# Expert bias kept on two partitions instead of 128, and the first four expert weights loaded earlier

### What does this kernel compute?

```python
x = layernorm(x + attention(x, W_Q, W_K, W_V, W_O))        # x: (8, 1024, 512)
logits = einsum('bsd,ed->bse', x, router_w) + router_b
probs = softmax(logits)
weights, top1 = max(probs), argmax(probs)
y_all = einsum('bsd,eod->bseo', x, expert_w) + expert_b    # only the top1 expert's row is used
x = layernorm(x + y_all[top1] * weights)
```

### Which lines change?

The bias buffer becomes 2 partitions high, and `pick_bias` becomes the first two rows of `neg_max`, a buffer of 32 partitions that attention used before. GpSimd no longer zeroes `bias` and the lower rows of `pick_bias`, and the semaphore `bias_clear` goes. The bias matmul so contracts over 2 rows and not over 128. GpSimd's constants wait for the last DMA out of `neg_max` instead of the last score maxima and the last use of `probs`. SyncE moves the bias into place before it waits for the constants, once the router's logits are done. In the last batch it issues the loads of experts 0 to 3 as soon as the last projections of unit 3 are done, ahead of the load of W_O, and not spread over unit 2.

```diff
-        with ..., nc.sbuf_tensor("bias", [P, EXPERTS * D], F32R) as bias:
+        with ..., nc.sbuf_tensor("bias", [2, EXPERTS * D], F32R) as bias:
...
-        with nc.sbuf_tensor("pick_bias", [P, P], F32R) as pick_bias:
-            pass
...
+        pick_bias = neg_max[0:2, :]
...
                 if last:
                     for i in range(2):
                         wait_job(sp, b, proj_full, ("p", UNITS - 1, 2 + i))
+                    for e in range(RAWS):
+                        load_expert(e)
                 scored(sp, b, GROUPS * 2)
                 sp.dma_start(q_st[WO_SET]..., w_vo[1]).then_inc(wo_in.sem, 16)
-                if last:
-                    for e in range(RAWS):
-                        scored(sp, b, GROUPS * 2 + 1 + 2 * e)
-                        load_expert(e)
...
             load_expert(EXPERTS - 1)
+            sp.wait_ge(logits_done.sem, logits_done.at(BATCHES, 0))
+            sp.wait_ge(bias_low, 1)
+            sp.dma_start(bias.rearrange("a (e n) -> a e n", n=D).bitcast(F32), bias_parts.bitcast(F32)).then_inc(bias_in, 16)
             sp.wait_ge(plan_consts, 1)
-            sp.wait_ge(bias_clear, 1)
-            sp.wait_ge(bias_low, 1)
-            sp.dma_start(bias[0:2, :].rearrange("a (e n) -> a e n", n=D).bitcast(F32), bias_parts.bitcast(F32))\
-                .then_inc(bias_in, 16)
...
             def plan_constants(b):
                 wait_job(pool, b, proj_free, ("o", ROWT - 2))
                 wait_job(pool, b, proj_free, ("o", ROWT - 1))
-                pool.wait_ge(max_free.sem, max_free.at(b, UNITS * MTILES))
-                weighed(pool, b, UNITS * GROUPS)
-                nc.gpsimd.memset(pick_bias[:, :].bitcast(F32), 0.0).then_inc(pool_step, 1)
-                pool.wait_ge(pool_step, 1)
-                done = 1
-                for ins in (nc.gpsimd.memset(pick_bias[0:2, :].bitcast(F32), 1.0),
-                            nc.gpsimd.memset(bias[:, 2 * BANK:].bitcast(F32), 0.0),
+                pool.wait_ge(neg_in.sem, neg_in.at(b, 16 * UNITS))
+                done = 0
+                for ins in (nc.gpsimd.memset(pick_bias.bitcast(F32), 1.0),
                             nc.gpsimd.memset(pad[:, 0:ID_COL], 0.0),
...
-                pool.wait_ge(logits_done.sem, logits_done.at(b, ROWT))
-                nc.gpsimd.memset(bias[:, 0:2 * BANK].bitcast(F32), 0.0).then_inc(bias_clear, 1)
...
-                    nc.tensor.matmul(expert_ps[s][:, :], pick_bias[:, :], bias[:, bass.ds(e * D, D)], start=True, stop=False)
+                    nc.tensor.matmul(expert_ps[s][:, :], pick_bias, bias[:, bass.ds(e * D, D)], start=True, stop=False)
```

More of the change, by code:

```diff
@@ L180, in layer @@
         q_st[1] = stack("q_stack1")
-        with nc.sbuf_tensor("last_weight", [P, 2 * KT * D], F32), nc.sbuf_tensor("bias", [P, EXPERTS * D], F32R) as bias:
+        with nc.sbuf_tensor("last_weight", [P, 2 * KT * D], F32), nc.sbuf_tensor("bias", [2, EXPERTS * D], F32R) as bias:
             pass
@@ L331, in layer @@
         plan_consts = sem("plan_consts")
-        bias_clear = sem("bias_clear")
         pool_step = sem("pool_step")
```

### What did one profiled run look like?

One profiled execution on the slowest core, in us unless ns is written; L12 is line 12 of the kernel. 1 busy time (PEld: TensorE's weight loads), 2 busy tenths in 40 slices (PEclk: granted clock), 3 DMA queues, 4 the chain that ended last, 5 costly groups with the idle time before them and its releaser, 6 DMA issues.

```text
span 2471.1 us, 41903 instructions
## 1 busy us (share of the span) xinstructions
PE 2314.3 (94%) x14080; PEld 1480.7 (60%) x14081; DVE 1458.7 (59%) x3929; ACT 1026.8 (42%) x2112; POOL 868.5 (35%) x1525
## 2 busy tenths in 40 slices
PE   1999999999999999999999999999999999949998
PEld 1754575547654775467555755476546654538887
DVE  2577366745755376646673666447753677466665
ACT  2245424452346334542455244623453245533333
POOL 2332324332423332323333242324233331336665
PEclk9999999999999999999999999999999999969999
DMA  8533144323632253215331453235321534234543
GB/s 294 164 82 97 63 119 144 103 70 86 179 78 95 75 176 80 91 52 166 106 106 61 110 155 103 68 87 167 81 104 47 152 93 139 73 113 147 154 149 120
DMA packets 131298, 281.07 MB, mean 114 GB/s; under 512 B 33096, under 2 KB 42320, under 8 KB 128818
## 3 DMA queue, kind: packets, MB, share of 16 engines
q1 hardware_dynamic: 102114, 210.76, 28.9%
q0 software_dynamic: 27472, 67.49, 9.2%
q10 hardware_dynamic: 1536, 0.53, 0.1%
HBM read 133.04 MB, written 46.48 MB: 73 GB/s over the span
## 4 chain that ended last, share of the span: by engine, by line
PE 79%; DVE 6%; SPq 5%; ACT 3%; DMA 2%; issue 2%; POOL 1%; POOLq 0%; ACTq 0%; DVEq 0%
PE y_ps L1359 12%; PE proj L1270 10%; PE den_ps L1359 10%; PE score L1339 10%; PE maxp L1327 8%; PE proj L1382 5%; PE proj L1283 5%; SPq L519 4%; PE maxp L1523 4%; PE score L1523 4%; PE proj L1327 3%; PE maxp L1339 2%; ACT probs L890 2%; PE score L1382 2%; DVE tile_max L1014 2%
## 5 line engine op out<-in xcount | busy, mean ns | idle before, releaser
L890 ACT ACTIVATE probs<-score 128x512 f32<-128x512 f32 (+3 forms) x1216 | 562.8, 493 | 547.8 <-PE score L1339 517.6
L726 POOL TENSOR_SCALAR_AFFINE_SELECT probs<-probs 128x256 f32<-128x256 f32 x512 | 218.1, 430 | 704.4 <-ACT probs L890 701.5
L1019 DVE CUSTOM_DVE_ANT_0 maxp<-maxp,mask_qk 128x384 f32<-128x384 f32 (+3 forms) x696 | 323.7, 506 | 219.9 <-PE maxp L1327 207.0
L1339 PE MATMUL score<-q_stack,k_stack 97*128 97x512 f32 (+2 forms) x1216 | 426.1, 373 | 24.1 <-ACT probs L890 22.6
L1270 PE MATMUL proj<-xt,w_qk 128*128 128x512 f32 x1284 | 363.2, 399 | 54.1 <-DMA w_qk<-w_qk_parts 53.8
L1327 PE MATMUL maxp<-k_stack,q_stack 96*128 96x512 f32 (+2 forms) x1024 | 330.2, 366 | 14.5 <-DMA k_stack<-parts 4.7
L1359 PE MATMUL y_ps<-probs,v 128*32 128x512 f32 (+3 forms) x3072 | 327.3, 498 | 12.1 <-DVE rows L1044 11.9
L1359 PE MATMUL den_ps<-probs,ones_f 128*32 128x512 f32 (+3 forms) x3072 | 319.0, 486 | 0.0
L1339 PEld LDWEIGHTS score<-q_stack,k_stack 97*128 97x128 f32 x1216 | 224.4, 189 | 141.4 <-ACT probs L890 95.6
L1270 PEld LDWEIGHTS proj<-xt,w_qk 128*128 128x128 f32 x1284 | 237.8, 190 | 110.5 <-DMA w_qk<-w_qk_parts 51.3
L1327 PEld LDWEIGHTS maxp<-k_stack,q_stack 96*128 96x128 f32 x1024 | 181.2, 189 | 140.5 <-DVE tile_max L1019 47.5
(11 more groups left out here) (164 smaller groups left out, 3165.9 us busy)
## 6 DMA issues: line engine op xcount, KB each, us to landing
w_qk<-w_qk_parts SPq DMA_DIRECT2D x64, 512.0 KB
q_stack<-w_vo_parts SPq DMA_DIRECT2D x16, 2048.0 KB, 8.1
q_stack<-parts SPq DMA_DIRECT2D x512, 64.0 KB
k_stack<-parts SPq DMA_DIRECT2D x512, 64.0 KB
rows<-dispatched SPq DMA_DIRECT2D x75, 257.0 KB
xt_raw<-x_t SPq DMA_DIRECT2D x32, 512.0 KB, 9.4
q_stack<-parts POOLq DMA_DIRECT2D x256, 64.0 KB, 2.3
k_stack<-parts POOLq DMA_DIRECT2D x256, 64.0 KB, 2.3
```

Of the source, the lines that this page charges most:

```text
L726: nc.gpsimd.affine_select(out=block, in_=block, compare_op=ALU.is_ge, fill=0.0, base=0, pattern=[[0, 2], [1, P]], channel_multiplier=-1)\
L890: nc.scalar.activation(probs[:, 4 * (n % PROBS) + h, c:BANK], score_bank(u, 4 * j + h)[:, c:BANK], ACT.Exp, scale=SCALE).then_inc(exp_done ...
L1019: top = nc.vector.tensor_tensor_reduce(out=tile, in0=tile, in1=mask_qk[:, BANK - cols:BANK], scale=1.0, scalar=-3.0e38, op0=ALU.add, op1=A ...
L1339: nc.tensor.matmul(score_bank(u, i)[:, c0:BANK], k_st[u % SETS][0:3 * DH + 1, h, kb * P:(kb + 1) * P], q_st[u % SETS][0:3 * DH + 1, h, t * ...
```

### What were the times without the change?

| what | value |
|---|---|
| time, median of 3 runs | 2469.95 us (2469.03 to 2472.89) |
| profiled execution, its own time | 2472.89 us |
| its span | 2471.1 us |
| PE busy | 2314.3 us (94%) |
| DVE busy | 1458.7 us (59%) |
| ACT busy | 1026.8 us (42%) |
| POOL busy | 868.5 us (35%) |
| mean granted clock | 0.988 |

### What was expected?

With TensorE busy for 94% of the span, only the chain of waits was taken to count. The normalization's 3.0 us less 0.5 us left 2.5 us: 2469.95 - 2.5 = about 2467.4 us, range 2463.0 to 2471.5 us.

### What happened to the run time?

New time over old: 1.0095, so slower.

| | before | after |
|---|---|---|
| time, median | 2471.42 us (2469.03 to 2473.88, 4 runs) | 2495.92 us (2491.47 to 2496.48, 4 runs) |
| profiled span | 2471.1 us | 2496.5 us |
| PE busy | 2314.3 us | 2342.1 us |
| mean granted clock | 0.988 | 0.989 |

The kernel became slower: the ratio after to before is 1.0095, with a 95% interval of 1.0078 to 1.0112. The mean granted clock is the same, so a lower clock of TensorE over the whole kernel is not what costs the time.

The account below looks back on a forecast made before the run.

Parts of the forecast that it names:

- the two-row matmul: Expert loop, 72 steps: the bias matmul streams the same 512 columns over 2 or 128 rows, so no change expected.
- The way to the other side: Expert loop: switching the array costs perhaps 0.1 us per step, 7 us in all, about 2474.5 us; slowdown over 0.2%: 0.11.
- The normalization: Last batch's closing stretch: dropping the bias memset returns about 3.0 us of VectorE scaling, less 0.5 us for the pads' memset.
- the short steps behind it: Last batch, from the scaling to the router at 2184.06 us: all should shift with the scaling, keeping the 2.5 us.
- The early expert loads: Unit 2, last batch: 4 MB, some 21 us of transfer, overlaps the last small row of maxima; slack should hide a few us.

### Why was the prediction wrong?

**What decided the time: the two-row matmul.** The forecast said that a bias matmul over 2 rows instead of 128 costs nothing, since it streams the same 512 columns. This is the step that failed. Cutting nothing but this matmul of the old kernel to two rows took it from 2468.17 to 2493.92 us (ratio 1.0115, interval 1.0098 to 1.0132), and the 72 steps of the loop took 272.7 us between first and last bias matmul instead of 244.9 us, the same as after the whole change. That is 27.8 / 71 = 0.39 us a step.

The traces place the time at the weight loads. In the old kernel the load for the first weight matmul starts 0.09 us after the bias matmul, while that is still running; with two rows it starts 0.43 us after. The load of the two rows starts 0.17 us after the load engine came free, and the next 128-row load 0.25 us after, both with nothing to wait for that the profile shows. These 0.42 us of idle time a step stand beside the 0.39 us that a step grew. The column count was indeed the same, but it is not the only thing that sets the time: whether the neighbours can overlap counts too.

Three runs narrow it down. With 33 rows in place of two the loop is as slow (272.3 us), with 65 rows as fast as with 128 (244.2 us, whole kernel 0.9997 of the old one). With the two-row matmul issued twice in each step the second one adds 0.24 us a step and has no gap ahead of it. So the price is per change between a matmul of at most 33 rows and one of at least 65, in and out, and neither per row nor per matmul. The Trainium skill's page "TensorEngine Tiling (Array Packing)", section "Tiling Modes", lists arrangements of the array that are 128, 64 or 32 rows high and states that changing between them drains TensorE. If 2 rows take the 32-row arrangement and 33 rows the 64-row one, that rule has both leave the 128-row arrangement and 65 rows not, and the traces agree: gaps at 2 and 33, none at 65. That it is this drain, and not another limit with its edge between 33 and 65, was not shown by itself.

**The way to the other side was named, and priced too low.** The forecast gave as its strongest rival that a two-row matmul between full-height ones costs a switch of perhaps 0.1 us a step, 7 us in all, and put the chance of any slowdown at 0.11. The place and the kind of cost were right, a price for a two-row matmul among full-height ones. Its size was a guess with no row behind it; it measured 0.39 us, four times as much. A loop that is short of nothing but TensorE time multiplies such a guess by 72, and the range of the forecast ended at 2471.5 us, below even this rival's own 2474.5 us.

**The normalization.** The forecast said that GpSimd's zeroing of the bias buffer holds up the layer norm's scaling on VectorE, so that dropping it returns 3.0 us, less 0.5 us for the memset that stays. On VectorE this came out: the longest scaling instruction of the last batch went from 3571 to 895 ns, and its last four from 4.94 to 2.26 us, 2.7 us less. In the kernel with the two-row matmul, dropping the zeroing alone took the longest from 3570 to 971 ns. What the 895 ns have beyond the usual 541 falls together with the small memset of the pads, which starts 0.06 us after this instruction. The page "SBUF — State Buffer" of the Trainium skill, section "Who interferes with whom", states that a VectorE instruction in a two-port mode and GpSimd exclude each other for a whole instruction, and if the scaling runs in such a mode, which no run here shows, an instruction caught behind the 2648 ns memset and the 518 ns one that follows it would take those two and its own 0.54 us, an estimate of 3.7 us; the trace comes near it with 3571 ns.

What missed is that the short steps behind it should all shift with it. From the first of the four scaling instructions to the router's first instruction it took 12.45 us before and 11.76 us after, only 0.7 us less. TensorE's granted clock was 1.00 until 2174 us before. After, it had fallen to 0.50, the lower of its two levels (1.2 GHz), by 2172 us, during a gap of 1.7 us in which TensorE had nothing to do. The next eight small logit matmuls took 1.71 us instead of 0.96, and the transposes behind them, no longer held up by VectorE, queued behind those. An early fall does not lengthen the stretch while the zeroing is there: in the kernel with 33 rows the clock fell 1.0 us into it, and it took 12.44 us. Once VectorE is faster, TensorE at the lower clock is what the rest waits for. With the zeroing the stretch took 10.85 to 12.45 us in five traces; without it 11.76 us in the two traces in which the clock fell after 0.6 and 0.7 us, and 8.54 us in the one in which it stayed at 1.00 for 6.5 us. The gain was there on VectorE each time. How much of it reached the router went with the time at which the clock fell; what moves that time from run to run stays open.

**The early expert loads.** The forecast said there was slack to hide them. There was not quite. The 16 KB of negated maxima landed in 6.3 us instead of 2.1 us among 4 MB of expert weights, TensorE waited 1.1 us for them, and the clock was 0.88 and 0.78 in the next two stretches of 5 us. From those maxima to the first split of an expert's weight it took 53.0 us, against 50.3 us before and 50.3 us in the kernel after with the loads put back in their old places. All seven traces without the early loads have 50.3 or 50.4 us there and a clock of 1.00, and the one with them has 53.0 us. The loss of 2.6 us is read from the traces alone, with one trace on its side; as a whole the kernel with the loads put back took 1.0118 of the old one's time, which does not separate it from the 1.0095 of the kernel after.

**The sum.** By the traces: -3.3 us that were already there at the copy of the negated maxima (a difference between the two traces, and not of the change), +2.6 us from the early loads, -0.6 us up to the router and -1.3 us from there to the loop, +27.8 us in the loop and +0.2 us in the tail: 25.4 us, the difference of the spans. The -1.3 us (29.3 us before, 28.0 us after) are not shown to be the change's either: in the four other traces of the old code up to the loop, this part took 27.8 to 28.6 us. The loop is the outcome; all the rest is small beside the spread of the old kernel's runs (2463.7 to 2475.0 us in 13 runs on one chip).

### What carries over to other kernels?

In this loop a matmul over 2 or 33 rows was not cheaper than one over 128, and between full-height matmuls it was dearer: 0.39 us for each one. If a small operand has to go in with full-height neighbours, contract over zeros or put several small matmuls side by side so that the change is paid once; 65 rows were as good as 128. When an edit touches one instruction in a loop bound by TensorE, price its neighbours' overlap as well, and look in the weight-load rows for idle time marked "issue", because the busy share of TensorE (94% before and after) hides it.

Large prefetches belong where no small transfer on the critical path is in flight. And where TensorE has gaps, a gain on another engine can be lost again: here 2.7 us on VectorE became 0.7 us at the router, with TensorE at the lower clock.

### What did the runs show of the hardware?

Going from 128-row matmuls to one of 2 or 33 rows left the weight load idle for 0.17 us, and going back for 0.25 us (0.36 us behind two small ones), at a granted clock of 1.00. At 65 rows there was no idle time. After a wait of TensorE of 1.1 us, amid dense work, the granted clock was 0.88 and then 0.78 in two stretches of 5 us, and the stretch that holds both took 2.6 us longer. Without the wait it stayed at 1.00, in seven traces. A 16 KB transfer on ScalarE's queue landed in 6.3 us with 4 MB of loads under way, and in 2.1 us without them.
